# Another order of the calls in a software-pipelined double-attention kernel

**Trace summary.** How to read it: one execution, slowest core, us unless ns; L and a number is a source line. 1 busy time by engine, 2 the same in 40 slices (tenths; PEclk the granted TensorE clock), 3 DMA queues, 4 the chain that set the end, 5 groups by cost and what they waited for, 6 DMA issues and landing times.

```text
span 3698.4 us, 114778 instructions
## 1 busy us (share of the span) xinstructions
PE 3427.4 (93%) x38842; PEld 2788.6 (75%) x38842; DVE 2269.9 (61%) x5540; ACT 2494.6 (67%) x4428; POOL 2070.6 (56%) x2307
## 2 busy tenths in 40 slices
PE   7899999999999999999999999999999999999999
PEld 7677787777777777777777777787777777777777
DVE  6566666566566656666655666665566666556665
ACT  3576676767767676776767677676767767676774
POOL 1565555556655555655555566555556655555664
PEclk6899999999999999999999999999999999999999
DMA  5211111221111122111112211111221111112111
GB/s 185 56 42 44 40 43 48 50 53 46 47 44 42 45 50 52 46 47 42 43 46 50 52 46 47 42 43 46 50 52 46 47 42 43 45 50 52 46 47 26
DMA packets 316267, 183.06 MB, mean 49 GB/s; under 512 B 50107, under 2 KB 315379, under 8 KB 315507
## 3 DMA queue, kind: packets, MB, share of 16 engines
q1 hardware_dynamic: 303936, 173.93, 18.5%
q10 hardware_dynamic: 11955, 3.04, 0.4%
HBM read 70.59 MB, written 24.67 MB: 26 GB/s over the span
## 4 chain that ended last, share of the span: by engine, by line
PE 44%; issue 20%; POOL 11%; DVE 7%; SPq 6%; ACT 5%; DMA 5%; POOLq 1%; ACTq 1%; DVEq 0%
PE bank L1487 41%; SPq L406 5%; DMA Qs<-cQ 5%; DVE mx L1104 4%; PE bank L1514 2%; ACT PT L811 2%; POOL rstd L598 2%; POOL cK L547 1%; POOL cQ L547 1%; ACT L794 1%; POOL c L592 1%; ACT P L810 1%; POOL X L517 1%; POOL rstd L597 1%; PE bank L1609 1%
## 5 line engine op out<-in xcount | busy, mean ns | idle before, releaser
L540 POOL TENSOR_TENSOR PT<-P,PT 128x512 f16<-128x512 f32 (+1 forms) x924 | 1066.9, 1156 | 808.5 <-ACT PT L811 806.2
L1487 PE MATMUL bank<-hT,w_ff_w 128*128 128x256 f16 x5440 | 644.0, 273 | 29.3 <-DVE G L1018 29.3
L1104 DVE TENSOR_REDUCE mx<-bank 128x4 f32<-128x512 f32 (+1 forms) x924 | 588.5, 682 | 115.7 <-PE bank L1487 108.3
L1487 PEld LDWEIGHTS bank<-hT,w_ff_w 128*128 128x128 f16 x5440 | 518.3, 98 | 100.5 <-DVE G L1018 41.0
L1487 PE MATMUL bank<-mxs,pick 84*128 84x128 f16 (+1 forms) x3696 | 513.6, 223 | 0.0
L1183 DVE SCALAR_TENSOR_TENSOR F<-bank,ff_b,gate 128x256 f32<-128x256 f32 x340 | 160.0, 481 | 435.9 <-ACT gate L794 435.9
L1487 PE MATMUL bank<-w_ff,F 128*128 128x320 f32 x1360 | 418.4, 443 | 1.3 <-DVE F L1183 1.3
L1487 PEld LDWEIGHTS bank<-mxs,pick 84*128 84x128 f16 (+1 forms) x3696 | 380.6, 105 | 4.0
L1487 PE MATMUL bank<-Ks,Qs 96*128 96x128 f16 x2640 | 236.0, 235 | 148.3 <-DMA Qs<-cQ 144.3
L1487 PEld LDWEIGHTS bank<-V,PT 128*128 128x128 f16 (+1 forms) x9504 | 336.2, 96 | 48.7 <-issue 23.5
L1487 PE MATMUL bank<-Qs,Ks 96*128 96x128 f16 x2640 | 359.3, 219 | 11.2 <-DVE mxs L1113 7.3
(11 more groups left out here) (290 smaller groups left out, 7310.6 us busy)
## 6 DMA issues: line engine op xcount, KB each, us to landing
Qs<-cQ SPq DMA_DIRECT2D x402, 64.0 KB, 2.6
Ks<-scratch_k SPq DMA_DIRECT2D x99, 160.0 KB, 4.6
Ks<-cK SPq DMA_DIRECT2D x198, 64.0 KB, 2.6
Q0s<-cQ SPq DMA_DIRECT2D x198, 60.0 KB
K0s<-cK SPq DMA_DIRECT2D x198, 60.0 KB
xin<-in_x SPq DMA_DIRECT2D x34, 320.0 KB, 3.5
out<-X SPq DMA_DIRECT2D x64, 160.0 KB, 1.8
xT<-in_xT SPq DMA_DIRECT2D x68, 128.0 KB, 2.1
```

Source lines behind the costliest of these rows:

```text
L540: nc.gpsimd.tensor_tensor(PT[0:keys, n % PT_SLOTS, 1, :], P[0:keys, n % P_SLOTS, :], PT[0:keys, n % PT_SLOTS, 0, :], ALU.subtract).then_in ...
L1104: nc.vector.tensor_reduce(mx[:, g % 2, 4 * u:4 * u + 4], bank[:, :].rearrange("p (h s) -> p h s", h=4)[:, :, 0:keys], axis=AX.X, op=ALU.ma ...
L1487: return nc.tensor.matmul(o, lhsT, rhs, start=start, stop=stop)
```

**Starting point.**

| what | before |
|---|---|
| median of three runs | 3697.75 us |
| profiled execution, its own time | 3700.3 us |
| span of the profiled execution | 3698.4 us |
| mean granted TensorE clock | 0.956 |
| TensorE matmuls busy | 3427.4 us, 93% |
| ScalarE busy | 2494.6 us, 67% |
| VectorE busy | 2269.9 us, 61% |
| GpSimd busy | 2070.6 us, 56% |
| TensorE's waits for the copy of `cQ` to `Qs`, all passes | 144.3 us |

**Computes.**

```python
# layer 0: cross attention with 8 heads; the last 4 context rows are extra tokens "ca"
query, keyt, valt = hidden @ Wq, enc @ Wk, enc @ Wv
hs = mha(query, keyt, valt, 8)                      # FIRST in the kernel
ca_q1 = einsum('btc,th->bch', ca, Wq_ca)[:, indices, :]
ca_hs1 = mha(ca_q1, residual, residual, 8)          # CA in the kernel
ca_hs2 = mha(ca_hs1 @ Wq, ca @ Wk_ca, ca @ Wv_ca, 8)
x = (hs + ca_hs2) @ Wout + b_out + residual
# layer 1: a transformer block with 20 heads of 16
h1 = ln(x);  x = mha(h1 @ q1, h1 @ k1, h1 @ v1, 20) @ o1_w + o1_b + x      # SELF
h2 = ln(x);  x = mha(h2 @ q2, ctx @ k2, ctx @ v2, 20) @ o2_w + o2_b + x    # CROSS
h3 = ln(x);  a, g = split(h3 @ ff_w1 + ff_b1)
x = (a * gelu(g)) @ ff_w2 + ff_b2 + x
```

**Modification.** The calls of the loop are put in another order on all five engines, and the job table with them. The diff speaks of the first part of a pass above all: `Q0T0`, `Q0T1`, `S0` and `S1` go ahead of `ff0`, the jobs `V0_0` and `mx0` ahead of `K1T0`, and `ff4`, `K0T0` and `vca` ahead of `S4`. GpSimd makes the token queries of the next pass ahead of the last two deviations of its loop and the biases at its start. SyncE issues the load of `M4` first and the stores of the output ahead of the last two chunks of `K2T`. The explicit load of ScalarE's exp table moves from the first part to the end of the loop. No operation is added and none is taken away; ScalarE gets one wait more, ahead of the loop. The streams of VectorE and the second halves of the others, left out here, follow the job table.

```diff
--- before.py
+++ after.py
@@ -119,12 +119,12 @@
 START = jobs_of("mT mB G")
 
 BODY = jobs_of("""
-    ff0 Q0T0 Q0T1 XT0_0 Q0T2 XT0_1 ff1 K1T0 K1T1 S0 S1 K1T2 Q1T0 S2 S3 mx0 Q1T1 Q1T2 V0_0 mx1 T0 T1
-    ff2 ff3 S4 S5 T2 vca S6 S7 V1_0 T3 S8 S9 mx2 S10 K0T0 T4 S11 T5 S12 S13 T6 V1_1 mx3 T7 caT0 caT1
-    T8 mT T9 T10 T11 T12 T13 mB ff4 outT1_0 ff5 ff6 ff7 outT1_1 K0T1 outM1_0 outM1_1 ff8 s4 XT1_0
-    XT1_1 ff9 Q2T0 Q2T1 Q2T2 K0T2 S14 S15 y1 S16 S17 S18 V0_1 K2T0 mx4 S19 S20 S21 T14 S22 S23 K2T1
-    S24 T15 S25 mx5 T16 S26 T17 T18 T19 T20 p4T T21 mx6 S27 T22 T23 y0 mx7 T24 T25 K2T2 outT2_0 V2_0
-    outT2_1 T26 T27 outM2_0 hs0 outM2_1 outT0_0 hs1 V2_1 outM0_0 outT0_1 XT2_0 XT2_1 G outM0_1
+    Q0T0 Q0T1 S0 S1 ff0 Q0T2 XT0_0 XT0_1 ff1 V0_0 mx0 K1T0 K1T1 T0 S2 K1T2 Q1T0 S3 ff2 Q1T1 ff3 ff4
+    Q1T2 K0T0 mx1 T1 vca S4 S5 V1_0 T2 S6 S7 T3 S8 S9 mx2 S10 K0T1 T4 T5 S11 V1_1 T6 S12 T7 S13 caT0
+    mx3 T8 caT1 T9 T10 T11 s4 K0T2 T12 mT T13 V0_1 outT1_0 ff5 outM1_0 outT1_1 ff6 outM1_1 mB XT1_0
+    ff7 K2T0 XT1_1 ff8 Q2T0 K2T1 Q2T1 Q2T2 ff9 S14 S15 S16 S17 y1 S18 S19 mx4 S20 S21 S22 T14 S23
+    S24 T15 S25 mx5 T16 p4T T17 T18 T19 T20 S26 T21 mx6 S27 T22 T23 y0 outT2_0 mx7 K2T2 T24 T25
+    outM2_0 outT2_1 V2_0 T26 T27 hs0 outM2_1 outT0_0 hs1 V2_1 outM0_0 outT0_1 XT2_0 XT2_1 G outM0_1
 """)
 TAIL = jobs_of(" ".join(f"ff{t}" for t in range(FFT)) + " y0 y1")
...
@@ -447,6 +447,7 @@
                 load_step(i + 1)
 
             def one_pass(i, stores):
+                load_products(i)
                 put_low(i, "Q0T", 0, Q0s, cQ, Q_PARTS)
                 put_low(i, "Q0T", 1, Q0s, cQ, Q_PARTS)
                 put_low(i, "Q0T", 2, Q0s, cQ, Q_PARTS)
@@ -456,20 +457,19 @@
                 put_split(i, "Q1T", 0, Qs, cQ, Q_PARTS)
                 put_split(i, "Q1T", 1, Qs, cQ, Q_PARTS)
                 put_split(i, "Q1T", 2, Qs, cQ, Q_PARTS)
-                load_products(i)
                 load_next(i)
                 put_low(i, "K0T", 0, K0s, cK, K_PARTS)
                 put_low(i, "K0T", 1, K0s, cK, K_PARTS)
                 stack_cross_keys(i)
                 put_split(i, "Q2T", 0, Qs, cQ, Q_PARTS)
                 put_split(i, "Q2T", 1, Qs, cQ, Q_PARTS)
+                put_next(i, "K2T", 0)
                 put_split(i, "Q2T", 2, Qs, cQ, Q_PARTS)
                 put_low(i, "K0T", 2, K0s, cK, K_PARTS)
-                put_next(i, "K2T", 0)
+                put_out(i, 0, stores)
+                put_out(i, 1, stores)
                 put_next(i, "K2T", 1)
                 put_next(i, "K2T", 2)
-                put_out(i, 0, stores)
-                put_out(i, 1, stores)
 
             for dst, n in ((ident[:, :], "ident"), (ln_b[:, :, :], "ln_b"), (ln_g[:, :, :], "ln_g"),
...
@@ -636,18 +636,18 @@
             nc.gpsimd.memset(whole[:, :, :], 0.0).then_inc(split_done, SPLITS_STEP)
             with nc.Fori(0, STEPS + 1, engines=[pool.engine], hint_back_edge=True) as i:
                 links[0] = 0
+                last_bias(i)
+                first_bias(i, 0)
+                low_context(i)
                 low_split(i, "K1T", 0, cK)
                 low_split(i, "K1T", 1, cK)
-                low_context(i)
+                first_bias(i, 1)
                 low_split(i, "K1T", 2, cK)
-                last_bias(i)
+                zero_bias(i, 0)
                 low_split(i, "Q1T", 0, cQ)
                 low_split(i, "Q1T", 1, cQ)
                 low_probabilities(i, 0)
                 low_split(i, "Q1T", 2, cQ)
-                first_bias(i, 0)
-                first_bias(i, 1)
-                zero_bias(i, 0)
                 zero_bias(i, 1)
                 low_probabilities(i, 1)
                 low_probabilities(i, 2)
...
@@ -664,33 +664,33 @@
                 low_probabilities(i, 13)
                 deviation(i, 1, 0)
                 deviation(i, 1, 1)
-                x_values(i, 0, OA)
                 low_split(i, "Q2T", 0, cQ)
                 low_split(i, "Q2T", 1, cQ)
                 low_split(i, "Q2T", 2, cQ)
+                second_bias(i, 0)
+                low_x(i)
+                x_values(i, 0, OA)
                 x_values(i, 1, OA)
                 low_probabilities(i, 14)
                 low_probabilities(i, 15)
                 low_probabilities(i, 16)
-                second_bias(i, 0)
                 low_probabilities(i, 17)
                 low_probabilities(i, 18)
-                second_bias(i, 1)
                 low_probabilities(i, 19)
                 low_probabilities(i, 20)
                 low_probabilities(i, 21)
                 low_probabilities(i, 22)
                 low_probabilities(i, 23)
+                second_bias(i, 1)
                 low_probabilities(i, 24)
                 low_probabilities(i, 25)
-                low_x(i)
+                deviation(i, 2, 0)
                 low_probabilities(i, 26)
                 low_probabilities(i, 27)
-                deviation(i, 2, 0)
                 deviation(i, 2, 1)
+                token_queries(i)
                 deviation(i, 0, 0)
                 deviation(i, 0, 1)
-                token_queries(i)
                 assert links[0] == POOL_LINKS
             last_bias(STEPS + 1)
 
...
@@ -875,73 +875,74 @@
             turn_factors(-1, PER["V"] - 1)
             high_tokens(-1, HEAD_JOBS)
             load_exp_table()
+
+            act.wait_ge(low_ready, 1)
             assert links[0] == ACT_HEAD_LINKS
             with nc.Fori(0, STEPS + 1, engines=[act.engine], hint_back_edge=True) as i:
                 L = LOOP_JOBS
                 order.restart()
                 links[0] = 0
-                gelu(i, L, 0)
+                split_context(i)
                 high_chunk(i, "Q0T", 0, cQ, CH0[0], FQ0)
                 high_chunk(i, "Q0T", 1, cQ, CH0[1], FQ0)
+                gelu(i, L, 0)
+                high_chunk(i, "Q0T", 2, cQ, CH0[2], FQ0)
                 high_blocks(i, "XT0_0", hTn, 0)
-                high_chunk(i, "Q0T", 2, cQ, CH0[2], FQ0)
                 high_blocks(i, "XT0_1", hTn, 1)
-                split_context(i)
                 gelu(i, L, 1)
+                first_part(i, "V0", 0, V0, HEADS0, D0, fixed[:, F0:F0 + 1])
+                high_maxima(i, 0)
                 high_shifted(i, "K1T", 0, cK, 0)
                 high_shifted(i, "K1T", 1, cK, 0)
+                exps(i, 0)
                 high_shifted(i, "K1T", 2, cK, 0)
                 high_shifted(i, "Q1T", 0, cQ, 3)
-                load_exp_table()
-                high_maxima(i, 0)
+                gelu(i, L, 2)
                 high_shifted(i, "Q1T", 1, cQ, 3)
+                gelu(i, L, 3)
+                gelu(i, L, 4)
                 high_shifted(i, "Q1T", 2, cQ, 3)
-                first_part(i, "V0", 0, V0, HEADS0, D0, fixed[:, F0:F0 + 1])
+                high_chunk(i, "K0T", 0, cK, CH0[0], FK0)
                 high_maxima(i, 1)
-                exps(i, 0)
                 exps(i, 1)
-                gelu(i, L, 2)
-                gelu(i, L, 3)
+                first_part(i, "V1", 0, V1, HEADS1, D1, V1_FACTOR)
                 exps(i, 2)
-                first_part(i, "V1", 0, V1, HEADS1, D1, V1_FACTOR)
                 exps(i, 3)
                 high_maxima(i, 2)
-                high_chunk(i, "K0T", 0, cK, CH0[0], FK0)
+                high_chunk(i, "K0T", 1, cK, CH0[1], FK0)
                 exps(i, 4)
                 exps(i, 5)
+                first_part(i, "V1", 1, V1, HEADS1, D1, V1_FACTOR)
                 exps(i, 6)
-                first_part(i, "V1", 1, V1, HEADS1, D1, V1_FACTOR)
+                exps(i, 7)
                 high_maxima(i, 3)
-                exps(i, 7)
                 exps(i, 8)
                 exps(i, 9)
                 exps(i, 10)
                 exps(i, 11)
+                high_chunk(i, "K0T", 2, cK, CH0[2], FK0)
                 exps(i, 12)
                 exps(i, 13)
-                gelu(i, L, 4)
+                first_part(i, "V0", 1, V0, HEADS0, D0, fixed[:, F0:F0 + 1])
                 high_out(i, 1, 0)
...
@@ -1798,37 +1800,39 @@
             with nc.Fori(0, STEPS + 1, engines=[pe.engine], hint_back_edge=True) as i:
                 L = LOOP_JOBS
                 filled[0] = 0
-                ff(i, L, 0)
                 chunk(i, "Q0T", 0, "Wq", x16, PASSES_X, AT0, CH0)
                 chunk(i, "Q0T", 1, "Wq", x16, PASSES_X, AT0, CH0)
+                scores(i, 0)
+                scores(i, 1)
+                ff(i, L, 0)
+                chunk(i, "Q0T", 2, "Wq", x16, PASSES_X, AT0, CH0)
                 turn_norm(i, 0, 0)
-                chunk(i, "Q0T", 2, "Wq", x16, PASSES_X, AT0, CH0)
                 turn_norm(i, 0, 1)
                 ff(i, L, 1)
+                values(i, "V0", 0, "Wv")
+                turn_maxima(i, 0)
                 chunk16(i, "K1T", 0, "k1")
                 chunk16(i, "K1T", 1, "k1")
-                scores(i, 0)
-                scores(i, 1)
+                exponents(i, 0)
+                scores(i, 2)
```

(165 more changed lines are left out.)

51 lines of the change are left out of this document (23 added, 28 removed).

**Effect.** Change in run time: -4.8%.

The changed kernel takes 3521.08 us (median of 4 runs, 3518.07 to 3530.41) against 3699.18 us before (4 runs): the ratio is 0.9524 with a 95% interval of 0.9503 to 0.9546. That is 178 us less. I had predicted 3454 us, so 67 us of the expected gain are missing; the range of 3410 to 3560 us holds the time.

The account below looks back on a forecast made before the run. TensorE was taken to bound the kernel; per pass, 8.2 us for the stop and low clock less 0.8 us for new waits, times 33, gives 244 us off 3697.75, so 3454 us, range 3410 to 3560.

Parts of the forecast that it names:

- the stop of TensorE ahead of the first scores of the self attention: At the first self-attention scores, TensorE stands still 4.12 us a pass until the stacked queries land; the stop should vanish.
- the low clock behind that stop: Behind the stop at the self-attention scores, clock at 0.50, then 0.65 over 4 us, losing 4.1 us of work a pass.
- The timing of the queue: SyncE's query copies: queue starts near 3.9 us into the pass, queries land at about 22.4, scores come at about 22.7.
- The allowance for new waits: Behind the self-attention scores' start, in the exponentials, and at the first self unit waiting for mx1: 0.8 us a pass lost.
- The sum: Whole kernel: 33 x (8.2 - 0.8) = 244 us off 3697.75, so 3454 us.
- the three jobs moved ahead of the scores: ff4, K0T0 and the token values, some 3.5 us together, put ahead of the self-attention scores, which come at about 22.7.

**Why the prediction was right, and where it missed.**

**The main cause was seen rightly: the changed order takes away the stop of TensorE ahead of the first scores of the self attention, and with it the low clock behind that stop.** Before, TensorE stood still there for 4.32 us a pass in the mean of 32 passes (4.12 us in the pass that was read), until the copies of the queries landed. The changed kernel took 3521.08 us against 3699.18 us. With all of the new order kept and a stop of 3.7 us put back at this place alone, by letting the first copy of the queries wait for a later low part, the kernel took 3692.98 us: 172 of 178 us were gone. The kernel before thus lost its time to this stop and the low clock behind it. Taking the stop away was necessary but not sufficient, as is shown further down.

**The timing of the queue was right.** The prediction let the first copy of the pass go 3.9 us into it, the queries land at 22.4 and TensorE reach the scores at 22.7 us. In the mean of 32 passes the trace shows the first copy at 3.87 us and the first copy of the self attention's queries at 18.43 us, which puts its landing at about 22.4 us (an estimate from the 3.96 us that it took before), and the scores start at 22.90 us. In the pass shown with the result the copies ahead went out more slowly, and the two meet at 23.04 us, still without a wait. Over all passes the wait for this copy fell from 144.3 to 0.5 us.

**The low clock was rightly counted as a cost of the stop, but its term was too large.** The prediction took 4.1 us a pass for it, from one pass that was read. TensorE's work takes 97.60 us a pass at full clock, as a kernel whose clock stayed at 1.00 in all of them shows (the changed one, with VectorE's look at the next input put later), and its busy time before was 100.59 us in the mean of 32 passes, so the low clock cost 3.0 us. The clock was at 0.50 for 10.2 us in the pass that was read, and for 7.1 us in the mean of 32. That a clock fall follows from the stop is shown by the kernel with the stop put back: the clock fell in each of 32 passes, and a pass had 1.60 us more of busy time beside 3.33 us more of idle time. Against the kernel whose clock stayed up the two are 2.33 and 3.73 us.

The Trainium skill, in "TensorE: Matmul & The Clock Gate", section "HAM oscillation — how this bites in real kernels", tells of a matmul kernel whose clock drops to half in each tile, since each tile waits for its DMA. The traces agree: behind the stop for a copy the granted clock was 0.50 here, and it was 1.00 where the copy came in time.

**A part of the clock's gain was lost again, by a cause that the prediction did not have.** In some of the passes TensorE of the changed kernel stops for up to 1.3 us in the stretch of exponentials, where it needs the turned row maxima of the second sequence (`mx3`), and the clock falls to 0.50 again. VectorE looks there for the extremes of the next input, whose load is at times late, and empties the bank of `mx3` only behind that look. Seven of the eight falls in 32 passes came behind such a stop; the eighth had no stop over 0.42 us in the 12 us ahead, and what brought it is open. With the look put behind `mx3`, none of 32 passes had a fall. The kernel took 3492.17 us and a pass 101.36 us instead of 102.50 us, with 97.60 us of busy time instead of 98.33 us.

**The allowance for new waits was a little small, and its places were wrong.** The prediction allowed 0.8 us a pass, for the stretch of exponentials and for the turned row maxima `mx1` just ahead of the self attention's scores. The stop went with 4.3 us, and the idle time fell by 3.0 us, so 1.3 us of new waits came, 0.4 us of them from the late load. The rest lies mostly at the row maxima of the cross attention, with 0.79 and 0.73 us in an ordinary pass against 0.29 and 0.33 us before, where the prediction had nothing; in the stretch of exponentials a wait of 0.36 us for GpSimd is new, and there is none at `mx1`.

**The sum.** Predicted: 4.1 (stop) + 4.1 (clock) - 0.8 (waits) = 7.4 us a pass. Measured: 4.3 + 2.3 - 1.3 = 5.3 us a pass. The clock is 1.8 us of the 2.1 us that are missing. Of these 1.1 us were never there, and 0.7 us came back as low clock elsewhere, mostly behind the late load. In 33 passes 2.1 us are 69 us, close to the 67 us that separate 3521 from 3454 us.

**What the prediction passed over: the three jobs moved ahead of the scores do not bring the gain by themselves.** It feared for the stretch of exponentials that lost them, and that was well founded. With only the three moved (a feed-forward block `ff4`, the first chunk `K0T0` of the first attention's keys, and the token values), the kernel took 3657.99 us, 40 us less than before: the stop at the scores shrank to 0.6 us, but TensorE waited 0.9 us right behind them, 0.6 us at the first exponents and 0.8 us for the probabilities, the clock fell in two places, and the idle time was 6.19 instead of 7.17 us a pass. With the new order ahead of the scores as well it took 3595.61 us; with the new order behind them instead, 3552.04 us. Added last, the new order behind the scores brings 75 us; added to the three jobs alone, 106 us. All that stands ahead of the scores, with the three jobs, brings some 70 to 100 us. So the two halves weigh about the same, and the sum counted no gain from the second.

Left open is how the half behind the scores divides between the exponentials of the self attention and the end of the pass. The kernel that was to tell, with the old end behind `ff8`, took 3594.80 us, but a stop of 0.9 and one of 1.7 us came up at the cross attention in it, probably since jobs that had stood there had been used further ahead.

**What to carry to other kernels.**

When the busiest engine stops once a pass for a transfer, count the stop and the low clock behind it, and take the clock term from the mean over many passes, not from the one pass that is looked at. Work that is moved in to fill a stop is missing where it stood; see there which engine sets the pace without it before you count the gain, and order the rest anew. An instruction that waits for a load which nothing urgent needs should not stand ahead of one on which the busiest engine depends: putting it three calls later was worth 29 us here.

**What the runs showed that I had not expected.**

- Short stops can bring the clock down too. In the changed kernel a single one of 1.34 us in the stretch of exponentials was followed by 0.50 of the clock from 1380 to 1386 us. With only the three jobs moved there were stops of 0.60 and 0.90 us some 2 us apart, and the clock was 0.66 in the mean of the 5 us around them. Yet two stops of 0.79 and 0.73 us at the row maxima of the cross attention, 3.5 us apart, left it at 1.00 in each of 32 passes. What tells these apart the runs do not show. The Trainium skill, in "TensorE: Matmul & The Clock Gate", section "A second HAM failure mode: psum-queue depth-cycling", tells of a kernel in which frequent short idle times make the clock swing between its two levels; the kernel with only the three jobs moved agrees, with a mean of 0.66 over one stretch of 5 us and of 0.81 and 0.85 over two others.
- The issue of one and the same DMA on SyncE took 0.33 us in one pass and 1.92 us in another; of its 34 issues in the changed kernel ten took over 0.9 us. The traces do not show why. Where such an issue made the load of the next input late and the clock fell behind the stop, a pass took up to 105.7 us instead of some 101.7 us.
